# Two convolution blocks on one core: the stacks' projection with one product per shifted stack, the centre stack in fp16 parts, loads released by parts, and the block convolution's odd taps in another bank

## The chip, the cores and the metric

The kernel is written by hand in Bass and runs on one core of a Trainium2 chip. The time is the device time of one execution in microseconds (us), from the first to the last instruction plus what little lies around it; lower is better. Beside it stand the engines by their short names: PE (TensorE, matrix products; its weight loads are PEld), DVE (VectorE), ACT (ScalarE), POOL (GpSimd) and SP (SyncE, which issues all DMAs here).

## The reference, cut to what matters

```python
# layer 0: x is (8, 128, 128, 128)
s = concat([x shifted up, x shifted down, x shifted left, x shifted right, x], axis=1)      # 5 stacks of 128 channels
y = dwconv1x1(s, w1, b1) + dwconv3x3(s, w2, b2, dilation 8) + dwconv3x3(s, w3, b3, dilation 12)
x = conv1x1(y, w4, b4) + x                                # 640 channels to 128
# layer 1
o = silu(dwconv3x3(einsum('bihw,io->bohw', x, lin1_w) + lin1_b, dw_w) + dw_b)
s = einsum('bcl,cd->bld', o, fc_in_w)                     # 32 features a pixel
y1 = mamba2(s, weights 0); y2 = flip(mamba2(flip(s), weights 1))
o = (y1 + y2) @ fc_out_w
g = sigmoid(conv1x1(batchnorm(o), conv4_w, conv4_b))
return g * x + x
```

`mamba2` projects s to z, x, B, C and a step dt, runs a causal convolution of four taps and a silu over x, B and C, and then a linear recurrence over the 16384 pixels, whose output is gated by silu(z) and normalised.

## The kernel before

**Channel stage.** For each of 128 channels the image lies with 32 blocks of 4 rows on the 128 partitions, and the dilated convolutions of all five stacks are products with banded (Toeplitz) matrices in fp16 parts (high and low), 15 passes. Stacks 0 to 3 (`four_stacks`) go to banks that DVE (rows 0 and 1) and ACT (rows 2 and 3) copy out; the centre stack (`center_stack`) goes to two banks that ACT copies to `y4`. SP stores stacks 0 to 3 to `stack_spill`, the edge columns' corrections to `edge_spill`, and the centre to `center_spill`. Its loop, one channel a turn: load the planes and taps of channel ch+2 (`load_channel`), then the stores of channel ch (`store_half` twice, `store_rest`); DMAs of one queue are issued in this order.

**Pixel stage.** The image is walked in tiles of 4 rows (T = 512 pixels, 32 tiles a batch, 8 batches). `run` writes the order out: in step t of batch b, every engine does its part of front tiles t, t-1, .. t-4 (the layer-0 projection `pointwise` of tile t-1, `lin` of t-2, the depthwise block convolution of t-4, `fc` of t-4) and of the scan of the batch before (`g`, and its second half `z` one step later). Batch 0 has the front alone; batches 1 to 7 carry front and scan; after them come a scan without front (with statistics, called the tail below) and a last pass. Steps 6 to 25 of a batch are a hardware loop with two steps a turn, the others are written out. An engine waits only by semaphores that others raise.

The names that the steps of the change touch:
- `pointwise` (PE, L1306 to L1321): five 128x128 products into `conv_bank` (bank 0). Stacks 2 and 3 are shifted by one column, so each is two products, one over 127 columns of each row and one over the wrapped column (4 columns a tile). Operands are float32. Part 0 (stacks 4 and 0) waits until all seven loads of the tile have landed; part 1 (stacks 1, 2, 3) waits for `correct` on POOL.
- `load_y` (SP, L514 to L522): seven DMAs, issued after `x1_done` of tile t-1, that is after DVE's `take_conv` (L1010) has taken the bank with bias and shortcut.
- `begin_block_conv` (ACT, L790 to L799) and `block_conv` (DVE, L1020 to L1038): nine taps in two running sums; ACT writes taps 0 and 1, DVE adds 2 to 8, even ones in bank 6, odd ones in SBUF (`chain`). The sum of tap 7 goes to `acc_odd`.
- `lin` writes `misc_bank` (bank 1), ACT's `take_lin` (L780) reads it; then `fc` (L1338) writes it, ACT's `late` (L813) and DVE's `rest_of_s` (L1044, raises `sl_done`) read it.
- `squares` (ACT L839), `norm` (DVE L1140 and L1142, the sum of squares and its epsilon), `normed` (POOL L706 and L708).

ACT's order in a step with both parts is: decays (L834, with a table load), inputs (L819 and L821, with a table load), squares L839, inputs L826 and L829, `smooth` L806, `take_lin` L780, `take_y` L844, `late` L813, borders L788 and L789, `begin_block_conv` L798 twice.

## Time and profile before

| | us |
|---|---|
| median of three runs | 6567.02 (6566.49 to 6568.94) |
| the profiled execution | 6578.6, its span 6576.9 |
| granted PE clock, mean | 0.936 of full speed |
| busy: PE, DVE, ACT, POOL | 5765.0, 4580.8, 3554.8, 2384.6 |
| channel stage | to about 1404 |
| batch 0 (front alone) | about 1427 to 1850 |
| batches 1 to 7 | about 1850 to 5500 |
| tail (scan and statistics) | to about 6050 |
| last pass | to the end |

Busy shares are means over stages with different limits, so each stage is read by itself: the windows give busy time of each engine in a stretch, the timeline gives the start and length of each instruction, and the distance between two starts of the same line is the length of a step. A PE instruction's busy time overlaps the next one's, so what a product costs is the distance from its start to the next start.

### The profile page before, as it was taken

To read this page: it belongs to the slowest core of one execution; us is meant where nothing else is said; L and a number is where in the kernel's file an instruction comes from. 1 tells how busy PE (TensorE), PEld (TensorE's weight loads), DVE (VectorE), ACT (ScalarE), POOL (GpSimd) and SP (SyncE) were. 2 spreads that over 40 slices of the span, in tenths; PEclk is the share of its full clock that TensorE was granted. 3 is DMA by queue.
4 is the path that set the end of the run, shared out by engine and by line. 5 is a ranking of instruction groups with operands and counts; after the bars stand their busy time and mean duration, and the time that the engine had idled before them with its cause. 6 is when DMAs were issued, how large, how long until landed. Compare 5 with 4: busy or idle time off the path is not lost.

```text
span 6576.9 us, 242737 instructions
## 1 busy us (share of the span) xinstructions
PE 5765.0 (88%) x89252; PEld 3189.0 (48%) x89252; DVE 4580.8 (70%) x8970; ACT 3554.8 (54%) x5626; POOL 2384.6 (36%) x3353
## 2 busy tenths in 40 slices
PE   8999999976679969969969988996996997998666
PEld 4444444432246646646646655664664664554222
DVE  4555555535569969969978986996996997776433
ACT  4555555533256646646656655664664664443555
POOL 0000000000046636636646655664663663554000
PEclk9999999988789989989989998998998998999888
DMA  7999999977646646646646655664664664665999
GB/s 281 334 334 335 332 336 336 333 262 167 154 140 184 181 123 183 187 120 188 184 122 183 183 160 145 186 185 125 184 184 120 183 182 144 183 181 166 388 426 411
DMA packets 851837, 1435.81 MB, mean 218 GB/s; under 512 B 106384, under 2 KB 550640, under 8 KB 792944
## 3 DMA queue, kind: packets, MB, share of 16 engines
q1 hardware_dynamic: 851440, 1430.90, 68.3%
q8 instruction: 203, 3.33, 0.2%
q14 instruction: 194, 1.59, 0.1%
HBM read 865.37 MB, written 565.19 MB: 218 GB/s over the span
## 4 chain that ended last, share of the span: by engine, by line
PE 33%; DVE 17%; issue 9%; DMA 9%; ACT 8%; DVEq 1%; SPq 1%; POOL 1%; ACTq 0%; POOLq 0%
DVE arena L1116 4%; PE bank L1370 4%; DMA result<-arena 3%; PE bank L1361 3%; DMA arena<-in_x 3%; PE bank L1316 2%; PE bank L1313 2%; PE bank L1421 2%; PE bank L1320 2%; PE bank L1314 2%; DMA arena<-y_spill 2%; PE bank L1329 2%; PE bank L1318 2%; ACT L834 2%; DVE bank L1033 2%
## 5 line engine op out<-in xcount | busy, mean ns | idle before, releaser
L1262 PE MATMUL bank<-arena 32*128 32x512 f16 x15360 | 880.1, 375 | 19.8 <-DVE arena L966 10.3
L1033 DVE SCALAR_TENSOR_TENSOR bank<-arena,dww,bank 128x512 f32<-128x512 f32 x1024 | 763.2, 745 | 35.1 <-ACT bank L798 35.1
L806 ACT ACTIVATE arena<-arena,dwb 128x512 f32<-128x512 f32 x256 | 184.9, 722 | 1101.9 <-DVE arena L1038 1101.9
L1033 DVE SCALAR_TENSOR_TENSOR arena<-arena,dww 128x512 f32<-128x512 f32 x768 | 772.3, 1006 | 0.0
L974 DVE TENSOR_SCALAR arena<-bank 128x512 f32<-128x512 f32 x512 | 329.7, 686 | 635.3 <-PE bank L1262 635.3
L706 POOL TENSOR_TENSOR rs<-ssq,minus_half 128x8 f32<-128x8 f32 x256 | 518.8, 2026 | 435.9 <-DVE ssq L1142 431.6
L698 POOL TENSOR_TENSOR arena<-arena 128x512 f32<-128x512 f32 x256 | 324.1, 1266 | 934.5 <-DVE arena L1128 934.5
L1262 PEld LDWEIGHTS bank<-arena 32*128 32x128 f16 x15360 | 371.4, 91 | 516.1 <-issue 107.8
L1116 DVE SCALAR_TENSOR_TENSOR arena<-arena,bank 128x64 f32<-128x64 f32 x2048 | 572.5, 280 | 68.4 <-PE bank L1409 3.6
L758 ACT ACTIVATE arena<-bank 128x512 f32<-128x512 f32 x512 | 276.5, 592 | 525.8 <-PE bank L1262 525.8
L658 POOL MEMSET arena<- 128x780 f32 x2 | 1.5, 747 | 1403.6 <-SPq L511 1403.6
L1275 PE MATMUL bank<-arena 32*32 32x512 f16 x15360 | 468.6, 375 | 0.0
L1361 PE MATMUL bank<-arena,wbc_h 128*64 128x512 f16 x3072 | 435.3, 394 | 18.9 <-DVE arena L1128 1.6
L1536 PE MATMUL bank<-arena,wfin 128*128 128x512 f32 x512 | 315.7, 775 | 153.6 <-DMA arena<-y_spill 145.8
L701 POOL TENSOR_TENSOR arena<-arena 128x512 f32<-128x512 f32 x256 | 392.0, 1531 | 20.1
L1370 PE MATMUL bank<-wtok_h,arena 128*128 128x128 f16 x6144 | 389.3, 220 | 0.0
L1219 DVE SCALAR_TENSOR_TENSOR arena<-arena 128x512 f32<-128x512 f32 x256 | 172.5, 690 | 297.8 <-ACT arena L893 163.9
L1313 PE MATMUL bank<-arena,w 128*128 128x512 f32 x512 | 294.5, 658 | 97.4 <-DMA arena<-in_x 96.4
L1370 PEld LDWEIGHTS bank<-wtok_h,arena 128*128 128x128 f16 x6144 | 345.5, 98 | 55.1 <-issue 55.1
L1338 PE MATMUL bank<-arena,fcdt 128*48 128x256 f32 x1024 | 180.2, 430 | 213.5 <-ACT arena L806 200.3
L834 ACT ACT_TABLE_LOAD x248 | 318.2, 1283 | 56.2 <-PE bank L1398 39.9
L819 ACT ACT_TABLE_LOAD x256 | 328.4, 1283 | 4.6
(226 smaller groups left out, 12330.7 us busy)
## 6 DMA issues: line engine op xcount, KB each, us to landing
stack_spill<-arena SPq DMA_DIRECT2D x256, 1024.0 KB, 4.0
arena<-stack_spill SPq DMA_DIRECT2D x257, 512.0 KB
arena<-s_spill SPq DMA_DIRECT2D x1024, 128.0 KB
arena<-stack_spill SPq DMA_DIRECT2D x514, 192.0 KB
arena<-y_spill SPq DMA_DIRECT2D x72, 1024.0 KB, 9.7
arena<-center_spill SPq DMA_DIRECT2D x257, 256.0 KB
arena<-in_x SPq DMA_DIRECT2D x257, 256.0 KB
arena<-in_x_planes SPq DMA_DIRECT2D x128, 512.0 KB, 6.0
```

The costliest lines, as they stand in the source:

```text
L701: pool.tensor_tensor(yz[:], ysum[:], zs[:], ALU.mult).then_inc(yz_done, 1)
L706: pool.tensor_tensor(rs[:], ssq[:], half[:], ALU.pow).then_inc(rs_done, 1)
L819: act.activation(Bs[:], pb[0][:], ACT.Silu, bias=cbB[:, 0:1], scale=1.0 / WSCALE).then_inc(bs_done, 1)
L834: act.activation(Lm.rearrange("p d m t -> p (d m t)"), ex_bank[:], ACT.Exp).then_inc(l_done, 1)
L974: dve.tensor_scalar(ya[ch.slot][:, hb * HB:(hb + 1) * HB, r, :], bank[r][:].rearrange("p (b w) -> p b w", w=W), 1.0 / WSCALE, None, ALU.mu ...
L1033: dve.scalar_tensor_tensor(rows(acc_odd) if j == 7 else sum_j, block_source(u, j), dww[:, j:j + 1], sum_j, ALU.mult, ALU.add).then_inc(dw_ ...
L1116: dve.scalar_tensor_tensor(dst, own[:, k, :], pd[g.slot][:, k:k + 1], pb[2 + k % 2][:, o:o + DI], ALU.mult, ALU.add).then_inc(h_done, 1)
L1262: ins = mm(bank[r][:], tw[g, j * TG:j * TG + 4 * MB], xx[g, bs, XB + COFF[j]:XB + COFF[j] + W], start=n == 0, stop=n == len(work) - 1)
L1275: ins = mm(bank[4 + hb][q * MB:(q + 1) * MB, :], tw[g, j * TG + 4 * MB:(j + 1) * TG], xx[g, hb * HB:(hb + 1) * HB, XB + COFF[j]:XB + COFF[ ...
L1313: mm(out, w4[:, 4, :], y[:, 4], start=True, stop=False)
L1361: ins = mm(pb[k][dir_rows(d), :], wbc_h[:, hw, d, k * DS:(k + 1) * DS], s4[g.slot][d][:, hs_, :], start=n == 0, stop=n == 2)
L1370: ins = mm(pb[2 + m // 2][:, o:o + P], s4[g.slot][d][:, hs_, m * P:(m + 1) * P], wtok_h[:, hw, d, :], start=False, stop=m % 2 + d == 2 and ...
```

## The change

1. PE, `pointwise`: the right and left stacks get buffers with one word more in front or behind, so that the shifted read is one product of 512 columns each (L1373, L1374); the wrapped column is written by POOL's `correct` at the place from which the shifted read takes it. The centre stack is one float32 product no more, but three fp16 products (high by high, high by low, low by high; L1368).
2. For that the channel stage stores the centre stack in fp16 parts: POOL's new `split_center` copies `y4` (128x1024, float32) to fp16 and subtracts, and SP's centre store waits for it. All stacks are scaled by `YSCALE` = 0.25, `w4` by its inverse.
3. SP: the seven loads of a tile are released in three parts: stack 0 and the centre after PE's part 0 of tile t-1 (`first_done`), stacks 1, 2 and 3 after its part 1 (`conv_done`), then the x1 store and the load of x after `x1_done`. Shapes of the loads stay.
4. ACT and DVE: the odd taps' running sum lies in `misc_bank` instead of SBUF. ACT's second L798 (now L852) waits for `sl_done` of the tile whose `fc` result lay in that bank, and PE's `lin` for tap 7.
5. The epsilon moves from DVE (L1142) to POOL.

```diff
         y4 = [wk([P, B, W]) for k in range(2)]
+        y4p = [wk([P, B, 2, W], F16) for k in range(2)]
...
-        chain = [bank[6][:], wk([P, T])]
+        chain = [bank[6][:], misc_bank[:]]
...
-                sp.wait_ge(out_act, ch.count(7))
+                sp.wait_ge(y4_split, ch.count(2))
                 sp.sem_inc(passed, 1)
-                sp.dma_start(s4_c[ch.c], y4[ch.slot].rearrange("p b w -> p (b w)")).then_inc(ya_stored[ch.slot], 16)
+                sp.dma_start(s4_c[ch.c], y4p[ch.slot].rearrange("p b h w -> p (b h w)").bitcast(F32)).then_inc(ya_stored[ch.slot], 16)
...
+            def load_first(n):
+                sp.dma_start(yt[n.slot][:, 0, 0:T - W], st_t[n.b, :, 0, n.i, W:T]).then_inc(y_loaded[n.slot], 16)
+                sp.dma_start(yt[n.slot][:, 0, T - W:T], st_t[n.b, :, 0, n.i, 0:W]).then_inc(y_loaded[n.slot], 16)
+                sp.dma_start(ycw[n.slot], s4_t[n.b, :, :, n.i, :]).then_inc(y_loaded[n.slot], 16)
             def load_y(n):
...
+                sp.dma_start(yt[n.slot][:, 1, W:T], st_t[n.b, :, 1, n.i, 0:T - W]).then_inc(y_loaded[n.slot], 16)
+                sp.dma_start(yt[n.slot][:, 1, 0:W], st_t[n.b, :, 1, n.i, T - W:T]).then_inc(y_loaded[n.slot], 16)
+                sp.dma_start(yrl[n.slot], st_t[n.b, :, 2:4, n.i, :]).then_inc(y_loaded[n.slot], 16)
+            def load_x(n):
                 sp.dma_start(xt[n.slot], x_d[n.b, :, bass.ds(n.i * T, T)]).then_inc(y_loaded[n.slot], 16)
...
+                if n:
+                    if u:
+                        sp.wait_ge(first_done, u.count())
+                        sp.sem_inc(passed, 1)
+                    load_first(n)
+                    if u:
+                        sp.wait_ge(conv_done, u.count())
+                        sp.sem_inc(passed, 1)
+                    load_y(n)
                 if u:
                     sp.wait_ge(x1_done, u.count())
                     sp.sem_inc(passed, 1)
                     sp.dma_start(x1_d[u.b, :, bass.ds(u.i * T, T)], x1[u.slot][:]).then_inc(x1_stored[u.slot], 16)
-                if t and (not t.known or t.c < NT):
-                    load_y(t.next(1))
+                if n:
+                    load_x(n)
...
+            def split_center(ch):
+                pool.wait_ge(ya_stored[ch.slot], ch.back(2).dma(4))
+                pool.sem_inc(passed, 1)
+                pool.wait_ge(out_act, ch.count(7))
+                pool.sem_inc(passed, 1)
+                pool.tensor_copy(y4p[ch.slot][:, :, 0, :], y4[ch.slot]).then_inc(y4_split, 1)
+                pool.wait_ge(y4_split, ch.count(2, 1))
+                pool.sem_inc(passed, 1)
+                pool.tensor_tensor(y4p[ch.slot][:, :, 1, :], y4[ch.slot], y4p[ch.slot][:, :, 0, :], ALU.subtract).then_inc(y4_split, 1)
...
             def normed(g):
-                pool.wait_ge(sum_done, g.count(2))
+                pool.wait_ge(sum_done, g.count())
                 pool.wait_ge(yt_done, g.back(1).count())
-                pool.tensor_tensor(rs[:], ssq[:], half[:], ALU.pow).then_inc(rs_done, 1)
-                pool.wait_ge(rs_done, g.count())
+                pool.tensor_tensor(rs[:], ssq[:], eps[:], ALU.add).then_inc(rs_done, 1)
+                pool.wait_ge(rs_done, g.count(2, 1))
+                pool.tensor_tensor(rs[:], rs[:], half[:], ALU.pow).then_inc(rs_done, 1)
+                pool.wait_ge(rs_done, g.count(2))
...
                     for j in range(2):
+                        if j == 1:
+                            act.wait_ge(sl_done, t.at(4).count())
                         act.activation(chain[j].rearrange("p (r w) -> p r w", w=W), block_source(u, j), ACT.Copy,
                                        scale=dww[:, j:j + 1]).then_inc(begun, 1)
...
+            link(dve.tensor_scalar(w4[:], w4[:], 1.0 / YSCALE, None, ALU.mult))
+            link(dve.tensor_copy(w4c_h[:, 0], w4[:, 4, :]))
+            link(dve.tensor_tensor(w4c_h[:, 1], w4[:, 4, :], w4c_h[:, 0], ALU.subtract))
...
-                dve.wait_ge(sum_done, g.count(2, 1))
-                dve.tensor_scalar(ssq[:], ssq[:], DI * 1e-5, None, ALU.add).then_inc(sum_done, 1)
...
-                        mm(out, w4[:, 4, :], y[:, 4], start=True, stop=False)
-                        mm(out, w4[:, 0, :], y[:, 0], start=False, stop=False)
+                        for n, (hw, hs_) in enumerate(((0, 0), (0, 1), (1, 0))):
+                            mm(out.rearrange("p (r w) -> p r w", w=W), w4c_h[:, hw, :], yc[u.slot][:, :, hs_, :], start=n == 0, stop=False)
+                        mm(out, w4[:, 0, :], y[:, 0], start=False, stop=False).then_inc(first_done, 1)
...
-                        mm(out[:, :, 0:W - 1], w4[:, 2, :], y[:, 2, :, 1:W], start=False, stop=False)
-                        mm(out[:, :, W - 1:W], w4[:, 2, :], y[:, 2, :, 0:1], start=False, stop=False)
-                        mm(out[:, :, 1:W], w4[:, 3, :], y[:, 3, :, 0:W - 1], start=False, stop=False)
-                        mm(out[:, :, 0:1], w4[:, 3, :], y[:, 3, :, W - 1:W], start=False, stop=True).then_inc(conv_done, 1)
+                        mm(out, w4[:, 2, :], yr[u.slot][:, 1:T + 1], start=False, stop=False)
+                        mm(out, w4[:, 3, :], yl[u.slot][:, 0:T], start=False, stop=True).then_inc(conv_done, 1)
...
                     pe.wait_ge(sl_done, t.at(5).count())
+                    pe.wait_ge(dw_chain, t.at(4).count(8, 6))
```

How it moves the instructions, at the places that the prediction speaks of. First ACT, in the hardware loop of a batch with both parts, the end of one step and the begin of the next, before (bank6 and bank1 are the banks of the even taps and of `misc_bank`; the names behind "waits" are the semaphores):

```order
L813 ACTIVATE arena<-bank1 112x256 [waits s_stored0]
L788 ACTIVATE arena<-arena 128x130 [waits o1_done]
L789 ACTIVATE arena<-arena 128x130
L798 ACTIVATE bank6<-arena,dww 128x512 [waits dw_chain,halo_done]
L798 ACTIVATE arena<-arena,dww 128x512
L833 ISA [waits m_done]
L834 ACT_TABLE_LOAD
```

and the same place now:

```order
L867 ACTIVATE arena<-bank1 112x256 [waits s_stored0]
L840 ACTIVATE arena<-arena 128x130 [waits o1_done]
L841 ACTIVATE arena<-arena 128x130
L852 ACTIVATE bank6<-arena,dww 128x512 [waits dw_chain,halo_done]
L852 ACTIVATE bank1<-arena,dww 128x512 [waits sl_done]
L887 ISA [waits m_done]
L888 ACT_TABLE_LOAD
```

The second one writes a bank and carries a wait; all of ACT's next step stands behind it.

Then SP in the same loop, from the x1 store to the loads of the next tile, before:

```order
L545 ISA [waits x1_done]
L545 DMA x1_spill<-arena 128x512
L517 DMA arena<-stack_spill 128x384
L519 DMA arena<-stack_spill 128x128
L520 DMA arena<-stack_spill 128x2x512
L521 DMA arena<-center_spill 128x4x128
L522 DMA arena<-in_x 128x512
L535 ISA [waits ynT_done]
```

and now:

```order
L529 ISA [waits first_two_stacks_done]
L529 DMA arena<-stack_spill 128x384
L530 DMA arena<-stack_spill 128x128
L531 DMA arena<-center_spill 128x4x128
L535 ISA [waits conv_done]
L535 DMA arena<-stack_spill 128x384
L537 DMA arena<-stack_spill 128x2x512
L573 ISA [waits x1_done]
L573 DMA x1_spill<-arena 128x512
L540 DMA arena<-in_x 128x512
L553 ISA [waits ynT_done]
```

The stacks' loads stand ahead of the x1 store and behind waits for PE; only the load of x is still behind DVE. (L517 and L519, and now L530 and L536, are the same shapes for stacks 0 and 1; one of each is shown, and the rows that only set up an address are left out.)

## Rows read from the trace of the kernel before

**Rows 1.** Windows: PE, PEld, DVE, ACT, POOL busy; PE clock, DMA share, GB/s
```profile
100.00:1400.00 1300.00, 1291.11 (x34912) 603.47 (x34900) 678.47 (x1450) 686.41 (x1088) 0.00 (x0) 1.00 0.91 333
1500.00:1800.00 300.00, 199.75 (x517) 85.01 (x515) 167.84 (x257) 89.75 (x181) 19.71 (x100) 0.81 0.69 165
2060.00:2180.00 120.00, 118.27 (x1626) 72.72 (x1626) 111.04 (x214) 80.03 (x131) 76.63 (x108) 1.00 0.65 184
```

**Rows 2.** Timeline of PE, two steps of batch 1 (start, length, instruction)
```profile
2097.14 1.08 PE L1313 MATMUL bank<-arena,w 128*128 128x512 f32 x2
2098.06 1.02 PE L1314 MATMUL bank<-arena,w 128*128 128x512 f32 x2
...
2101.04 1.01 PE L1318 MATMUL bank<-arena,w 128*128 128x508 f32 x2
2101.89 0.28 PE L1319 MATMUL bank<-arena,w 128*128 128x4 f32 x2
2102.03 1.10 PE L1320 MATMUL bank<-arena,w 128*128 128x508 f32 x2
2102.96 0.28 PE L1321 MATMUL bank<-arena,w 128*128 128x4 f32 x2
...
2110.80 1.51 PE L1370 MATMUL bank<-wtok_h,arena 128*128 128x128 f16 x24
2112.15 1.08 PE L1313 MATMUL bank<-arena,w 128*128 128x512 f32 x2
...
2126.66 1.08 PE L1313 MATMUL bank<-arena,w 128*128 128x512 f32 x2
```

**Rows 3.** Timeline of ACT, the same two steps
```profile
2108.53 0.71 ACT L798 ACTIVATE arena<-arena,dww 128x512 f32<-128x512 f32 x1
...
2113.61 0.63 ACT L839 ACTIVATE arena<-arena 128x512 f32<-128x512 f32 x1
```

**Rows 4.** Timeline of DVE, the same two steps
```profile
2099.85 0.69 DVE L1140 TENSOR_REDUCE ssq<-arena 128x8 f32<-128x512 f32 x1 [0.96 <-ACT arena L839]
...
2100.92 0.69 DVE L1096 TENSOR_TENSOR arena<-arena 128x512 f32<-128x512 f32 x1 [0.18 <-issue]
...
2108.63 0.42 DVE L1044 TENSOR_TENSOR arena<-bank,arena 112x256 f16<-112x256 f32 x1
...
2114.27 0.69 DVE L1140 TENSOR_REDUCE ssq<-arena 128x8 f32<-128x512 f32 x1 [0.23 <-ACT arena L839]
```

**Rows 5.** Costliest groups, all stages: DVE's taps, and one of POOL
```profile
L1033 DVE SCALAR_TENSOR_TENSOR bank<-arena,dww,bank 128x512 f32<-128x512 f32 x1024 | 763.2, 745 | 35.1 <-ACT bank L798 35.1
L1033 DVE SCALAR_TENSOR_TENSOR arena<-arena,dww 128x512 f32<-128x512 f32 x768 | 772.3, 1006 | 0.0
...
L701 POOL TENSOR_TENSOR arena<-arena 128x512 f32<-128x512 f32 x256 | 392.0, 1531 | 20.1
```

**Rows 6.** Timeline of PE: first and 32nd tile of batch 0, and two steps between
```profile
1426.78 2.05 PE L1313 MATMUL bank<-arena,w 128*128 128x512 f32 x2 [23.02 <-DMA arena<-in_x]
...
1723.69 0.64 PE L1338 MATMUL bank<-arena,fcdt 128*48 128x256 f32 x4 [0.83 <-issue]
...
1732.85 1.09 PE L1338 MATMUL bank<-arena,fcdt 128*48 128x256 f32 x4 [2.26 <-ACT arena L806]
...
1785.43 2.04 PE L1313 MATMUL bank<-arena,w 128*128 128x512 f32 x2 [4.04 <-DMA arena<-in_x]
```

**Rows 7.** Windows of batch 0: two neighbouring stretches
```profile
1720.00:1725.00 5.00, 3.74 (x15) 1.67 (x14) 0.96 (x2) 1.32 (x4) 0.30 (x2) 1.00 0.92 304
1725.00:1731.00 6.00, 5.59 (x16) 2.38 (x15) 5.19 (x9) 1.49 (x3) 0.33 (x3) 1.00 0.46 55
```

**Rows 8.** Timeline of the channel stage: DVE, SP, PE
```profile
717.10 0.17 DVE L952 TENSOR_TENSOR mid_w<-arena 128x5 f32<-128x5 f32 x1 [0.22 <-DMA arena<-in_traw]
...
719.48 0.33 SPq L494 DMA_DIRECT2D center_spill<-arena  x1
...
722.76 1.48 PE L1262 MATMUL bank<-arena 32*128 32x512 f16 x24
```

More of the change, by code:

```diff
@@ L42 @@
 WSCALE = 1024.0
+YSCALE = 0.25
+GAP = 2
 CREDIT = 128
@@ L195, in program @@
         cbias = sb("cbias", [P, 1])
+        w4c_h = sb("w4c_h", [P, 2, C], F16)
+        eps = sb("eps", [P, M * 2])
         half = sb("minus_half", [P, M * 2])
@@ L246, in program @@
         ed = [wk([P, B, NE]) for k in range(2)]
+        y4p = [wk([P, B, 2, W], F16) for k in range(2)]
         reset(0)
         work_all = arena[:, 0:18 * T]
-        yt = [arena[:, 18 * T + k * 7 * T:18 * T + k * 7 * T + 5 * T].rearrange("p (s t) -> p s t", t=T) for k in range(2)]
-        xt = [arena[:, 18 * T + k * 7 * T + 5 * T:18 * T + k * 7 * T + 6 * T] for k in range(2)]
+        y_at = [18 * T + k * 7 * T for k in range(2)]
+        yt = [arena[:, y_at[k]:y_at[k] + 2 * T].rearrange("p (s t) -> p s t", t=T) for k in range(2)]
+        yr = [arena[:, y_at[k] + 2 * T:y_at[k] + 3 * T + 1] for k in range(2)]
+        yl = [arena[:, y_at[k] + 3 * T + 1:y_at[k] + 4 * T + 2] for k in range(2)]
+        yrl = [arena[:, y_at[k] + 2 * T:y_at[k] + 2 * T + 2 * (T + GAP)].rearrange("p (s t) -> p s t", t=T + GAP)[:, :, 0:T] for k in range(2)]
+        yc = [arena[:, y_at[k] + 5 * T:y_at[k] + 6 * T].bitcast(F16).rearrange("p (r h w) -> p r h w", h=2, w=W) for k in range(2)]
+        ycw = [arena[:, y_at[k] + 5 * T:y_at[k] + 6 * T].rearrange("p (r w) -> p r w", w=W) for k in range(2)]
+        xt = [arena[:, y_at[k] + 6 * T:y_at[k] + 7 * T] for k in range(2)]
         y_past = [arena[:, 18 * T + k * 7 * T:18 * T + (k + 1) * 7 * T].rearrange("p (b t) -> p b t", t=T) for k in range(2)]
@@ L541, in step @@
                 u = t and t.on(1)
+                n = t.next(1) if t and (not t.known or t.c < NT) else None
+                if n:
[7 more added lines that the diff above has]
+                    load_y(n)
                 if u:
@@ L576, in lead_in @@
             def lead_in(t):
+                load_first(t)
                 load_y(t)
+                load_x(t)
             def load_past(g):
@@ L653, in _ @@
             pool.tensor_copy(ident_h[:], ident[:]).then_inc(prep, 1)
+            pool.memset(eps[:], DI * 1e-5).then_inc(prep, 1)
+            pool.wait_ge(prep, 18)
             pool.wait_ge(ready, 1)
+            def split_center(ch):
[7 more added lines that the diff above has]
+                pool.tensor_tensor(y4p[ch.slot][:, :, 1, :], y4[ch.slot], y4p[ch.slot][:, :, 0, :], ALU.subtract).then_inc(y4_split, 1)
+            with pool.Fori(0, C // 2) as v:
+                for k in range(2):
+                    split_center(Chan(v, k))
             pool.wait_ge(a_end, 1)
@@ L837, in squares @@
                 act.wait_ge(yz_done, g.count())
-                act.wait_ge(sum_done, g.back(1).count(2))
+                act.wait_ge(sum_done, g.back(1).count())
                 act.activation(ysq[:], yz[:], ACT.Square).then_inc(ysq_done, 1)
@@ L1307, in pointwise @@
                 if u:
[L1308 to L1309 removed]
+                    y, out = yt[u.slot], conv_bank[:]
                     if part == 0:
```

34 lines of the change are left out of this document (16 added, 18 removed).

## The prediction

> **What bounds the kernel now.** I read the windows by stage first. The channel stage is PE: 1291 of 1300 us, with DVE and ACT at about half [rows 1]. Batch 0 is not: PE is busy 200 of 300 us at a granted clock of 0.81, and its first product of a tile waits for the loads, whose last is x [rows 1, 6]. Batches 1 to 7 have PE at 118.3 and DVE at 111.0 of 120 us, full clock [rows 1]; there the question is which chain closes. The timeline of PE gives the step: from 2097.14 to 2126.66 are two steps, 29.52 us, so 14.76 each, but they are 15.01 and 14.51 [rows 2], and DVE waits 0.96 and 0.23 us for ACT's squares before L1140 [rows 4]. So PE's own work is about 14.5 us a step, and a chain over ACT and DVE of nearly that length ends now and then later. Tail and last pass have nothing of this change on their path (the tail's POOL adds one short instruction, in a chain with slack beside full PE), I cost them at nothing.
>
> **PE in a step with both parts.** Costs are distances between starts [rows 2]. Removed: the float32 centre product, 2098.06 - 2097.14 = 0.92. Added: three fp16 products over 512 columns. The nearest fp16 row has 24 products over 128 columns in 2112.15 - 2110.80 = 1.35, so 0.225 for 512 columns, three 0.68. That is -0.24. Removed: two 4-column products, 0.14 and, at the second, the gap to the next start of the same kind, 0.14. The product between them takes 2102.96 - 2102.03 = 0.93 where the one before it takes 0.85: -0.08. Sum -0.6 us a step (0.5 to 0.7).
>
> **Odd taps on DVE.** Three of the eight taps have both tensors in SBUF, 1006 ns against 745 with one in a bank [rows 5]: -0.78 us a step of DVE busy. Two of the three (taps 3 and 5) stand ahead of L1140, where DVE already waits for ACT [rows 4], so what they give makes that wait longer and moves nothing. The third, tap 7, stands behind it and runs at the bank's price already. POOL's sums run beside the first two; they may shorten (L701 has 1531 ns, [rows 5]), also ahead of ACT's squares, which ACT reaches by its own queue. The Trainium skill (SBUF — State Buffer, the section on the doors to the memory) says that a DVE instruction with two SBUF inputs and a POOL instruction that reads SBUF exclude each other for their whole length. The dear and the cheap row agree with it; if DVE's busy time were the bound, the rule would promise 0.78 us a step, and that is no part of my sum.
>
> **Epsilon moved.** From L1140 to L1096 DVE takes 2100.92 - 2099.85 = 1.07 us [rows 4]; without L1142 and its wait for L1140 the next start comes after one 512-element instruction, 0.65. So -0.42 on DVE's chain. POOL pays about 0.3 for it, ahead of a transpose that PE reaches about 0.7 us later; it is hidden, and if that slack is gone it costs some 0.1 a step.
>
> **The new wait is the step's new bound.** ACT's second tap now waits for DVE's L1044 (`sl_done`), and all of ACT's next step is queued behind it. That closes a ring of one step: ACT second tap to squares, 2113.61 - 2108.53 = 5.08, squares to L1140, 2114.27 - 2113.61 = 0.66 [rows 3, 4], L1140 to L1044, 2108.63 - 2099.85 = 8.78, less 0.42, so 8.36, L1044 itself 0.42 and about 0.1 until a waiter starts [rows 4]. Sum 14.62 us. Before, ACT began its second tap at 2108.53, ahead of L1044 at 2108.63, so this is a real wait. PE alone would need 14.5 - 0.6 = 13.9, so the ring decides: 14.62 against 14.76, -0.14 a step. Of the 31 distances between the 32 tiles of a batch, 28 have this form: 7 x 28 x 0.14 = -27. In the first three of a batch no block convolution runs yet and PE is alone, so -0.6 counts: 7 x 3 x 0.6 = -12. Bounds for the ring: the waiter's start adds 0.05 to 0.2 and the moved epsilon gives 0.35 to 0.45, so 14.55 to 14.8; 0 to -41 us.
>
> **`lin`'s new wait** for tap 7 costs nothing: PE's products ahead of it already wait for DVE instructions behind tap 7.
>
> **Batch 0.** 31 distances from 1426.78 to 1785.43 are 11.57 us a tile [rows 6]. The loads' shapes stay, they are released some us earlier. A lower bound for a tile is the chain ACT, DVE, ACT, PE, by the two `fc` products with a wait for ACT between them: 1732.85 - 1723.69 = 9.16, so at most 31 x 2.4 = 75 us. The upper bound is nothing: the DMA share is 0.69 on average, and neighbouring stretches have 0.92 at 304 GB/s and 0.46 at 55 GB/s [rows 1, 7], that is, the queue is never empty, and part of the loads runs slowly whoever waits. I take a third, -25: the slow part can now start while PE works on the tile and run beside fast transfers. The Trainium skill (DMA: Bandwidth & Descriptors, latency and other measured facts) says that a row pitch in HBM of 2 MiB, which the stacks have, lowers a copy's rate to 164 from 207 GB/s. By it the slow part is a matter of layout, which this change leaves, and batch 0 would give nothing; the total would be 25 us higher. Here rows at 304 and 55 GB/s stand side by side, which pitch alone doesn't tell.
>
> **Channel stage.** `split_center` gives POOL, idle until now, a copy of 1024 elements a partition and a subtraction of as many. The nearest row is a two-input sum over 512, 1531 ns, beside DVE, so the subtraction is at most 3.1; a pass at half its price a word for the copy, and both at two thirds of it when nothing disturbs, gives 3.1 to 5.3 for the pair; I take 3.5. PE does not read it. What is queued behind it is SP: the centre store, at 719.48 now [rows 8], and behind that the next channel's planes and taps. The taps land just in time already (DVE waits 0.22 at 717.10), but their chain reaches PE only through ACT's copies ahead of the second half's products (722.76, [rows 8]), with 1 to 2 us between, and they land in a queue that is less full. So nothing a channel, and once, at the end of the stage, where nothing hides it, +3.5 us. The weights' three preparations on DVE fall into a wait for the first loads.
>
> **Sum.** -27 - 12 - 25 + 3.5 = -60 us. The profiled execution took 6578.6, so 6518.6; the median of the runs is 11.6 lower, 6567.0, and the prediction is made for it: 6507 us.
>
> **Rivals.**
> 1. *The new wait doesn't bind*, because DVE reaches L1044 earlier than I count. Then PE (13.9 to 14.2) sets the step, -0.6 to -0.8 less than now: 7 x 28 x 0.6 = -118, with the rest -151 at most; about 6440. For it: PE and the ring lie only 0.7 us apart. Against: every link of the ring is busy time without a gap. Chance 0.13.
> 2. *SP's queue in the channel stage makes it slower.* If POOL needs 5.3 us instead of 3.5, planes and taps are issued 1.8 us later still; ACT's and DVE's copies come later than PE's second half by the difference over the slack. It decides from about 4.6 us on; at 5.3 it is 0.7 us a channel, 126 channels: +88, so -60 + 88 = +28, 6595 us. For it: DVE's wait at 717.10, PE without slack in this stage. Against: DMA share 0.91 leaves a little room, and nothing else runs on POOL. Chance 0.1.
> 3. *The new ring eats the gain* (14.76 or more a step) and batch 0 gives nothing, as with the slow loads: only the first steps remain, -12 + 3.5: 6558, within the noise. Chance 0.1.
> 4. My forecast, ring at 14.55 to 14.75 and batch 0 between 0 and -60: 6475 to 6540. Chance 0.67.
>
> **Numbers.** A difference under 0.2% (13 us) can't be told from none by a measurement of this kernel, so faster means under 6554, slower over 6580. Faster: cases 1 and 4, 0.8; same 0.1; slower 0.1. The range 6450 to 6556 takes in case 4 and its neighbours on either side, most of 3 and the nearer end of 1.
>
> **What would show it.** In the profile after: a step of 14.6 in batches 1 to 7, both steps of a turn alike; ACT's second tap with idle time of about 0.5 before it, ended by DVE's L1044 of now; DVE with 1 to 2 us idle ahead of the sum of squares; PE with some 0.5 us idle a step; 10 to 11.5 us a tile in batch 0; the channel stage at 10.7 us a channel and its end some 3.5 us later. Steps under 14.3, or a channel over 10.8, would make the prediction wrong.

## The result, and the profile after

| | before | after |
|---|---|---|
| median (lowest to highest), four runs each on one chip | 6567.98 (6566.49 to 6571.74) | 6532.67 (6523.03 to 6542.66) |
| span of the profiled execution | 6576.9 | 6540.9 |

The ratio is 0.9946, 95% interval 0.9928 to 0.9963: 35 us less, where 60 less had been forecast (6507; range 6450 to 6556). The time lies in the range, but mostly because two larger misses cancel. First products of four tiles in the timeline of TensorE (PE) after the change, which answer to [rows 6]; in order the first and the last tile of batch 0, the first of batch 1 and the last of batch 7:

```profile
1499.49 1.01 PE L1368 MATMUL bank<-arena,w4c_h 128*128 128x512 f16 x2 [25.26 <-DMA arena<-in_x]
...
1797.06 0.81 PE L1368 MATMUL bank<-arena,w4c_h 128*128 128x512 f16 x3 [0.17 <-DMA arena<-in_x]
...
1874.08 0.81 PE L1368 MATMUL bank<-arena,w4c_h 128*128 128x512 f16 x3
...
5473.66 0.82 PE L1368 MATMUL bank<-arena,w4c_h 128*128 128x512 f16 x3
```

The kernel before has 1426.78, 1785.43, 1864.11 and 5508.27 in these places. The differences of these numbers, beside the terms of the prediction:

| stretch | before | after | change | predicted |
|---|---|---|---|---|
| start to first product (channel stage) | 1426.8 | 1499.5 | +72.7 | +3.5 |
| batch 0 | 437.3 | 374.6 | -62.7 | -25 |
| batches 1 to 7 | 3644.2 | 3599.6 | -44.6 | -39 |
| the rest of the span | 1068.6 | 1067.2 | -1.4 | 0 |
| sum | 6576.9 | 6540.9 | -36.0 | -60.5 |

**Batches 1 to 7.** Three timelines of the changed kernel, against [rows 2 to 4]: PE's first product of three steps, ACT's second tap and squares, DVE's sum of squares and its scaled sums (L1101 was L1044):

```profile
2102.94 0.81 PE L1368 MATMUL bank<-arena,w4c_h 128*128 128x512 f16 x3
...
2117.52 0.81 PE L1368 MATMUL bank<-arena,w4c_h 128*128 128x512 f16 x3
...
2132.11 0.81 PE L1368 MATMUL bank<-arena,w4c_h 128*128 128x512 f16 x3
```
```profile
2099.88 0.69 ACT L852 ACTIVATE bank<-arena,dww 128x512 f32<-128x512 f32 x1 [0.37 <-DVE arena L1101]
...
2104.95 0.63 ACT L893 ACTIVATE arena<-arena 128x512 f32<-128x512 f32 x1
...
2114.45 0.69 ACT L852 ACTIVATE bank<-arena,dww 128x512 f32<-128x512 f32 x1 [0.46 <-DVE arena L1101]
```
```profile
2105.61 0.69 DVE L1197 TENSOR_REDUCE ssq<-arena 128x8 f32<-128x512 f32 x1 [1.87 <-ACT arena L893]
...
2114.00 0.42 DVE L1101 TENSOR_TENSOR arena<-bank,arena 112x256 f16<-112x256 f32 x1
```

Every step inside the hardware loop is 14.58 now, and the ring can be followed through the rows: second tap 2099.88, squares 2104.95 (5.07 later), sum of squares 2105.61 (0.66), scaled sums 2114.00 (8.39), second tap 2114.45 (0.45), 14.57 in all. ACT's wait, DVE's longer wait and the even steps are those forecast. Outside the loop they are not all even: in each of the seven batches the 27th distance between two tiles is 15.9 to 18.0 us, where the kernel before has 14.6 to 14.9 (see e6 and e8).

**Channel stage.** Windows of PE, PEld, DVE, ACT, POOL over 1300 us, with PE's clock, DMA share and GB/s (against the first line of [rows 1]), and the waits of that stretch (us in total, times, longest):

```profile
100.00:1400.00 1300.00, 1244.42 (x33328) 578.89 (x33324) 807.30 (x1390) 661.18 (x1041) 369.26 (x231) 0.99 0.87 319
```
```profile
DVE mid_w L1009 <- DMA arena<-in_traw: 211.6, 102, 2.9
...
ACT arena L800 <- DVE arena L1014: 70.3, 59, 2.7
...
PE bank L1317 <- ACT arena L809: 46.6, 24, 2.2
```

PE did 47 us less of work in the stretch. Of the 127 distances between the last product groups of two channels, 103 are as before (10.6 to 10.9, one 11.1), 16 are 13.05 to 13.11 and 8 are 14.66 to 14.79, irregularly. In all 24 long ones PE is idle for 2.1 to 2.2 us. The two kinds differ by the clock, as the windows of one of each show:

```profile
405.94:418.99 13.05, 10.76 (x313) 4.99 (x299) 8.36 (x13) 5.78 (x10) 3.16 (x2) 1.00 0.96 330
496.40:511.12 14.72, 12.42 (x312) 5.58 (x298) 8.32 (x13) 5.77 (x10) 3.17 (x2) 0.88 0.95 351
```

In the second, PE's granted clock fell to about half, the lower of its two levels (1.2 and 2.4 GHz), for some 3 us behind the idle time, and the 60 products there took 5.10 us instead of 3.43. So the stage lost 24 x 2.25 us by the wait and 8 x 1.65 by the clock, 67 us. The first kind of channel in the timeline (L507 is the centre store, L487 and L492 the loads of planes and taps; DVE L1009, L1011 and L1014 prepare the taps, L1021 and L800 split planes and taps):

```profile
402.84 0.33 SPq L507 DMA_DIRECT2D center_spill<-arena  x1
403.57 0.35 SPq L487 DMA_DIRECT2D arena<-in_x_planes  x1
404.25 0.35 SPq L492 DMA_DIRECT2D arena<-in_traw  x1
...
409.67 0.17 DVE L1009 TENSOR_TENSOR mid_w<-arena 128x5 f32<-128x5 f32 x1 [2.46 <-DMA arena<-in_traw]
409.80 1.04 POOL L694 CAST arena<-arena 128x1024 f16<-128x1024 f32 x1 [7.19 <-ACT arena L814]
409.87 1.15 DVE L1011 TENSOR_TENSOR mid_t<-mid_mask,mid_w 128x160 f32<-128x160 f32 x1
...
411.02 2.13 POOL L697 TENSOR_TENSOR arena<-arena 128x1024 f16<-128x1024 f32 x1 [0.18 <-POOL arena L694]
411.05 2.28 DVE L1014 TENSOR_TENSOR arena<-arena,mid_t 128x160 f32<-128x160 f32 x1
...
413.36 0.87 ACT L800 ACTIVATE arena<-arena 128x800 f16<-128x800 f32 x1 [2.64 <-DVE arena L1014]
...
414.14 1.07 ACT L809 ACTIVATE arena<-bank 128x512 f32<-128x512 f32 x2
...
415.26 1.04 PE L1317 MATMUL bank<-arena 32*128 32x512 f16 x16 [2.13 <-ACT arena L809]
```

The taps were issued behind the centre store and landed 5.42 us later (404.25 to 409.67). POOL began to split the centre stack 0.13 us after their first use: the next two small DVE operations took 1.15 and 2.28 us, 0.325 in the mean before. Their ends follow POOL's (L1014 ends at 413.33, L697 at 413.15). ACT's L800 waits for them, ACT's eviction L809 is queued behind L800, and PE waits 2.13 us for the bank. That is a chain of two links, lateness and collision.

The trace says when it costs something. From 50 us on, L1014 took over 2 us, beside POOL's subtraction, in just the 24 long channels. In the 101 others, where the taps were waited for up to 2.5 us and L1014 met at most the cast (1.0 to 1.2 us), PE waited 0.4 us in all (gaps over 0.3 us). The repeat a0 has 28 such channels, e2 24 and e4 30, with the same division. So lateness of this size alone costs nothing. The experiments ask what brings the collision.

### The profile page after: what moved, and what is told of

Read it like the earlier page. It is cut to its first block, busy times and chain, and to the rows that moved or that the text cites. A ratio compares the mean times of both kernels' runs of the same rounds, so it can differ in the third digit from the quotient of the medians.

```text
span 6540.9 us, 243461 instructions
## 1 busy us (share of the span) xinstructions
PE 5678.5 (87%) x88484; PEld 3020.8 (46%) x88484; DVE 4501.6 (69%) x8717; ACT 3567.2 (55%) x5626; POOL 2688.1 (41%) x3866
## 4 chain that ended last, share of the span: by engine, by line
DVE 21%; PE 20%; ACT 13%; issue 12%; DMA 8%; DVEq 2%; POOL 1%; SPq 1%; ACTq 1%; POOLq 0%
DVE arena L1173 6%; DMA result<-arena 4%; ACT L888 3%; PE bank L1503 3%; DVE bank L1090 3%; DVE arena L1090 2%; ACT L873 2%; DMA arena<-in_x 2%; PE bank L1424 2%; ACT arena L875 2%; DMA arena<-y_spill 2%; DVE arena L1157 2%; DVE arena L1163 2%; PE bank L1415 2%; DVE arena L1179 2%
## 5 line engine op out<-in xcount | busy, mean ns | idle before, releaser
L1090 DVE SCALAR_TENSOR_TENSOR bank<-arena,dww,bank 128x512 f32<-128x512 f32 x1536 | 1057.8, 751 | 35.0 <-ACT bank L852 35.0
L1317 PE MATMUL bank<-arena 32*128 32x512 f16 x15360 | 894.8, 379 | 73.3 <-ACT arena L809 53.1
L747 POOL TENSOR_TENSOR arena<-arena 128x512 f32<-128x512 f32 x256 | 324.9, 1269 | 847.2 <-DVE arena L1185 847.2
L694 POOL CAST arena<-arena 128x1024 f16<-128x1024 f32 x128 | 135.8, 1061 | 1036.3 <-ACT arena L814 1016.9
L809 ACT ACTIVATE arena<-bank 128x512 f32<-128x512 f32 x512 | 275.4, 589 | 504.1 <-PE bank L1317 504.1
L1197 DVE TENSOR_REDUCE ssq<-arena 128x8 f32<-128x512 f32 x256 | 175.1, 684 | 425.0 <-ACT arena L893 425.0
L757 POOL TENSOR_TENSOR rs<-rs,minus_half 128x8 f32<-128x8 f32 x256 | 425.4, 1662 | 20.1
L852 ACT ACTIVATE bank<-arena,dww 128x512 f32<-128x512 f32 x512 | 348.2, 690 | 81.8 <-DVE arena L1101 73.6
L1424 PE MATMUL bank<-wtok_h,arena 128*128 128x128 f16 x6144 | 391.1, 221 | 0.0
L755 POOL TENSOR_TENSOR rs<-ssq,eps 128x8 f32<-128x8 f32 x256 | 142.4, 556 | 570.5 <-DVE ssq L1197 570.5
L1383 PE MATMUL bank<-arena,lin 128*128 128x512 f32 x512 | 293.9, 657 | 80.1 <-DVE arena L1090 79.9
L750 POOL TENSOR_TENSOR arena<-arena 128x512 f32<-128x512 f32 x256 | 326.2, 1274 | 20.1
```

What stands on the lines that cost most here:

```text
L747: pool.tensor_tensor(ysum[:], t1[:], t2[:], ALU.add).then_inc(ysum_done, 1)
L750: pool.tensor_tensor(yz[:], ysum[:], zs[:], ALU.mult).then_inc(yz_done, 1)
L757: pool.tensor_tensor(rs[:], rs[:], half[:], ALU.pow).then_inc(rs_done, 1)
L852: act.activation(chain[j].rearrange("p (r w) -> p r w", w=W), block_source(u, j), ACT.Copy, scale=dww[:, j:j + 1]).then_inc(begun, 1)
L1090: dve.scalar_tensor_tensor(rows(acc_odd) if j == 7 else sum_j, block_source(u, j), dww[:, j:j + 1], sum_j, ALU.mult, ALU.add).then_inc(dw_ ...
L1317: ins = mm(bank[r][:], tw[g, j * TG:j * TG + 4 * MB], xx[g, bs, XB + COFF[j]:XB + COFF[j] + W], start=n == 0, stop=n == len(work) - 1)
```

## Experiments

Each kernel was timed beside runs of the kernel before on the same chip. The chips differ: the kernel before has medians of 6577.51 (e1 to e4), 6580.61 (a0, e5 to e7) and 6561.13 (e8 to e11). So ratios are compared, and lengths of stretches only within a set.

| label | median | ratio to before (95%) | first product | batch 0 | batches 1 to 7 | step |
|---|---|---|---|---|---|---|
| changed kernel | 6532.67 | 0.9946 (0.9928, 0.9963) | 1499.5 | 374.6 | 3599.6 | 14.58 |
| e1_center_store_late | 6485.37 | 0.9850 (0.9836, 0.9864) | 1429.3 | 386.9 | 3604.3 | 14.58 |
| e2_pool_after_taps | 6563.60 | 0.9980 (0.9970, 0.9990) | 1497.9 | 389.2 | 3599.8 | 14.58 |
| e3_center_f32 | 6499.92 | 0.9877 (0.9862, 0.9891) | 1427.9 | 391.1 | 3615.6 | 14.58 |
| e4_odd_taps_sbuf | 6555.70 | 0.9969 (0.9960, 0.9978) | 1509.4 | 385.0 | 3595.1 | 14.28/14.39 |
| a0_repeat | 6570.15 | 0.9981 (0.9968, 0.9994) | 1513.9 | 380.5 | 3600.3 | 14.58 |
| e5_pool_after_next_taps | 6689.56 | 1.0168 (1.0155, 1.0182) | 1632.1 | 384.1 | 3604.2 | 14.58 |
| e6_late_store_late_loads | 6514.00 | 0.9902 (0.9887, 0.9917) | 1430.2 | 422.8 | 3590.4 | 14.58 |
| e7_late_store_taps_sbuf | 6463.99 | 0.9827 (0.9814, 0.9841) | 1430.5 | 385.1 | 3581.5 | 14.28/14.40 |
| e8_early_loads_batch0_only | 6419.37 | 0.9787 (0.9773, 0.9800) | 1429.2 | 366.7 | 3550.6 | 14.28/14.39 |
| e9_x_load_first | 6432.26 | 0.9810 (0.9796, 0.9823) | 1428.8 | 361.0 | 3568.8 | 14.28/14.40 |
| e10_epsilon_on_dve | 6458.27 | 0.9844 (0.9830, 0.9857) | 1429.5 | 370.4 | 3588.2 | 14.43/14.55 |
| e11_loads_1024 | 6444.53 | 0.9826 (0.9812, 0.9839) | 1429.8 | 377.5 | 3566.4 | 14.28/14.40 |

### The channel stage: e1, e2, e3, e5

**e1**: SP issues a channel's centre store behind the next channel's loads.

```diff
-                    load_channel(Chan(v, k + 2))
-                    store_channel(Chan(v, k))
+                    load_channel(Chan(v, k + 3))
+                    store_center(Chan(v, k))
+                    store_channel(Chan(v, k + 1))
```

> The changed kernel, but in the channel stage SP issues the centre store of a channel behind the next channel's two loads instead of ahead of them (it still waits for POOL's two operations). Theory (the loads of planes and taps stood behind POOL's split in SP's queue, so the taps came late and then met POOL on the way): the wait of DVE's first tap operation for in_traw falls from 211.6 us in all to under 20 us, the taps are prepared before POOL begins, channels take 10.6 to 10.9 us again instead of 10.8 to 14.7, the first pointwise product comes at about 1432 instead of 1499.5 and the time is about 6466 us (ratio to the kernel before 0.985). Rival (the 13 us channels come from POOL's two-input operation itself, wherever the loads stand): the channel stage stays within 15 us of what it was, about 6520 us.

DVE's taps and POOL in the timeline of e1:

```profile
406.40 0.15 DVE L1016 TENSOR_TENSOR mid_w<-arena 128x5 f32<-128x5 f32 x1
406.59 0.33 DVE L1018 TENSOR_TENSOR mid_t<-mid_mask,mid_w 128x160 f32<-128x160 f32 x1
...
406.95 0.32 DVE L1021 TENSOR_TENSOR arena<-arena,mid_t 128x160 f32<-128x160 f32 x1
...
409.08 1.04 POOL L701 CAST arena<-arena 128x1024 f16<-128x1024 f32 x1 [7.51 <-ACT arena L821]
```

The first product comes at 1429.3, channels are 10.61 and 10.85 without exception, DVE never waits for `in_traw` and its taps are done 2 us ahead of POOL. POOL's subtraction still takes 2.13 us and still lengthens DVE's split of the planes (1888 ns in the mean, 1213 before), where nobody waits. The theory's number, 6466 on the first chip (0.985), is the one measured.

**e2** and **e5**: POOL waits until DVE has prepared taps, then splits.

> The changed kernel, but POOL begins the split of a channel's centre stack only when DVE has added the centre taps of the next channel, so that its two-input subtraction can't hold DVE's three small operations (1.15 and 2.28 us where 0.33 is usual). SP's order stays as it is. If the collision of POOL and DVE is the cost: DVE's tap operations are all at 0.33, ScalarE's wait of 70 us for them goes, channels under 11.2 us, time about 6475 us. If the queue is the cost: the split now ends later still in the channels whose taps were late, the next loads go out later, and the stage is as long as before or longer: 6530 to 6600 us.

e2 misses its question: `finish` prepares the taps of a channel at the start of the evictions of the one before, so when POOL splits channel ch, DVE is at the taps of ch + 2, and the wait for those of ch + 1 holds nothing. The third tap operation is at 997 ns in the mean (0.9 us in the changed kernel). e2 is a repeat of the changed kernel, and its ratio is that of a0. e5 names the right channel:

```diff
+                if after:
+                    pool.wait_ge(ta_added, Chan(ch.v, ch.k + 2).count(3))
```

> The changed kernel, but POOL begins the split of a channel only when VectorE has added the centre taps of the channel two further on, the ones that it prepares at that time. If POOL's subtraction holding VectorE (third tap operation 0.91 us in the mean, 0.33 undisturbed) is what makes the 13 us channels: all three tap operations at 0.33, ScalarE's wait for them (70 us in all) near zero, channels at 10.6 to 11.1, and the stage 40 to 60 us shorter than that of the changed kernel. If the loads' place in SP's queue is the root: they wait for a split that now begins later still, the taps are awaited for 200 us or more in all, and a ring of taps, split, store, loads and landing (0.9 + 3.4 + 0.7 + 1.4 + about 5 = 11.4 us) sets the channel: no shorter than now.

All three tap operations are undisturbed (326 ns), and the stage is 118 us longer than a0's, most channels at 12.0 to 12.7. The waits of e5 between 100 and 1400:

```profile
DVE mid_w L1014 <- DMA arena<-in_traw: 470.6, 105, 5.2
...
PE bank L1322 <- ACT arena L814: 158.9, 102, 2.2
```

Its ring closes through the transfers: taps issued at 608.83, used at 613.54, POOL from 614.92 to 619.02, store, next taps issued at 620.66. The collision has also moved, to the split of the taps (DVE 2911 ns, 983 before), so e5 takes away one collision and brings another one and more lateness; it doesn't separate them. What separates them is the division of the channels above, and e1, which keeps POOL's split and takes away lateness and cost together. So the collision is the last link, and the place of the loads in SP's queue is the cause.

**e3** undoes the fp16 parts.

> The changed kernel with one part undone: the centre stack is stored as one f32 map behind ScalarE's eviction, POOL does nothing in the channel stage, and the batches use one f32 product for it instead of three of fp16. If POOL's split is the whole cost of the channel stage (by either way): channels at 10.6 to 10.9 us, first pointwise product at about 1430, and, since VectorE and ScalarE's ring sets the step and TensorE is idle for a few tenths in it, steps of batches 1 to 7 stay at 14.59: about 6470 us. If TensorE counts in the step, its product costs about 0.3 us more a step, 7 x 32 x 0.3 = 67 us: about 6535 us.

Channels are regular at 10.61 and 10.85, as in e1. The loop's steps stay at 14.58 with the float32 product, since the ring sets them. The three first steps of batch 1, which PE sets, are 13.39, 13.69 and 13.69 instead of 12.97, 13.43 and 13.42. In the later batches they add 0.8 a batch, some 6 us in all. The span is 13 us longer than e1's, and the median of 6500 lies between the two cases of the expectation; the rest lies in batch 0 (4 us) and in single steps outside the loop, and was in neither case.

**a0** is the changed kernel again.

> The changed kernel, unchanged, on the same chip and beside the same runs of the kernel before as the three others of this set. The run that made POOL wait for the taps named the wrong channel: its wait was for taps that VectorE had prepared ten microseconds earlier, so it was a repeat of the changed kernel but for one instruction, and came out at a ratio of 0.998 where the changed kernel had 0.9946. If that difference is the chip and the irregular channels, this run lies between 0.993 and 0.999; if the wait cost something, at 0.9946 again.

0.9981 (0.9968 to 0.9994): on this chip the change is worth 4 to 21 us, not 35. The first product is at 1513.9 where it had been at 1499.5, with 28 long channels instead of 24, so how often a channel runs into the collision differs from run to run; the runs span 6538.43 to 6587.33 (11 runs), those of e1 6472.62 to 6490.03 (4 runs). The 0.9946 holds for its own runs alone: e2, nearly the same kernel on another chip, has 0.9980.

### The odd taps' bank and the step: e4, e7, e10

**e4** takes the odd taps back to SBUF.

```diff
-        chain = [bank[6][:], misc_bank[:]]
+        chain = [bank[6][:], wk([P, T])]
...
-                        if j == 1:
-                            act.wait_ge(sl_done, t.at(4).count())
...
-                    pe.wait_ge(dw_chain, t.at(4).count(8, 6))
```

> The changed kernel with one part undone: the odd taps of the block convolution are summed in SBUF again, and ScalarE's second tap and TensorE's projection no longer wait for that bank. If the ring through the bank sets the step (second tap, squares, sum of squares, scaled sums, second tap: 14.59): ScalarE's 0.37 to 0.46 us of waiting ahead of its second tap goes, VectorE's chain instructions cost 1006 ns instead of 751 three times in a step where POOL reads beside it, and the step comes out between 14.2 and 14.5: time 6440 to 6515 us. If the bank was worth its ring (VectorE's own work is the bound without it): the step is 14.7 or more, time 6550 us or more. The channel stage and batch 0 stay within their run-to-run spread.

The steps are 14.28 and 14.39, as the ring theory has it, but the time was not: 6555.7 is only 8 us under e2, the repeat on the same chip. The channel stage has 30 long channels (24 in e2), and the seven batches gained 5 us where 0.25 a step had promised some 40. Single steps outside the loop had grown, up to 19.2 (17.8 in e2).

**e7** has e1 and e4 together.

> e1_center_store_late and e4_odd_taps_sbuf together. Sums of what each did: the channel stage ends at about 1402 and the first product comes at 1430 (-68 us against the changed kernel), steps of batches 1 to 7 at 14.28 and 14.39 by turns instead of 14.58, of which e4 kept only 5 us in 3600 since stretches at the ends of the loops grew. So 6475 to 6485 us, a ratio to the kernel before of 0.984 to 0.985. If the irregular steps at the loops' ends (15 to 18 us) come from the channel stage's lateness, they don't come back and it is 6450.

0.9827, a little better than the first case (0.984 to 0.985); the long steps stayed.

**e10** gives VectorE the epsilon back, in e7.

> e7_late_store_taps_sbuf with one more part undone: epsilon is added by VectorE again, behind the sum of squares, instead of by POOL. This tests what bounds the step when the odd taps are in SBUF: VectorE is idle for 0.5 to 0.7 us of 14.34 there (ahead of the sum of squares). If VectorE is the bound, its added operation on 128x8 (0.1 to 0.2 us with its wait) comes in full: steps of 14.45 to 14.55, 25 to 45 us more in all, 6490 to 6510 us. If ScalarE or a ring past VectorE is the bound, the step stays at 14.34 and the time at 6464.

The added operation takes 0.17, and the steps are 14.43 and 14.55, 0.15 longer:

```profile
2102.83 0.69 DVE L1200 TENSOR_REDUCE ssq<-arena 128x8 f32<-128x512 f32 x1 [0.24 <-ACT arena L896]
2103.55 0.17 DVE L1202 TENSOR_SCALAR ssq<-ssq 128x8 f32<-128x8 f32 x1
```

So the added operation counts nearly in full. But VectorE is not busy without a gap: it still waits for ACT's squares ahead of its sum (0.24 here, 0.47 and 0.73 in e7). What sets the step with the odd taps in SBUF is again a ring over both engines, as e7 shows, first ACT (L865 is `smooth`, L898 the squares), then DVE (L1100 is what `smooth` waits for):

```profile
2107.82 0.72 ACT L865 ACTIVATE arena<-arena,dwb 128x512 f32<-128x512 f32 x1 [3.83 <-DVE arena L1100]
...
2116.66 0.63 ACT L898 ACTIVATE arena<-arena 128x512 f32<-128x512 f32 x1
...
2122.12 0.72 ACT L865 ACTIVATE arena<-arena,dwb 128x512 f32<-128x512 f32 x1 [3.86 <-DVE arena L1100]
```
```profile
2117.32 0.69 DVE L1202 TENSOR_REDUCE ssq<-arena 128x8 f32<-128x512 f32 x1 [0.47 <-ACT arena L898]
...
2121.28 0.69 DVE L1100 TENSOR_TENSOR arena<-arena,bank 128x512 f32<-128x512 f32 x1
```

`smooth` to squares 8.84, squares to sum 0.66, sum to L1100 3.96, L1100 to `smooth` 0.84: 14.30. The epsilon lies between the sum and L1100; the dear taps 3 and 5 lie ahead of the sum, where DVE waits anyway, and cost nothing here either.

Against e9 and e11, which ran on the same chip and differ from e7 in their loads alone, the batches 1 to 7 of e10 are 19 to 22 us longer; the ratio to e7 gives +11, with intervals of 9 on either side. Both are below the 25 to 45 expected.

### Batch 0 and the loads: e6, e9, e11, e8

**e6**: e1 with all loads of a tile behind x1, as before the change.

> The kernel with the late centre store (e1_center_store_late), with the other part of the change undone: all loads of a tile are issued when its x1 is done, as in the kernel before, and none after its first or last products. If the earlier release made batch 0 shorter (374.6 us from its first product to that of batch 1 in the changed kernel, 386.9 in e1, 437.3 before): 425 to 440 us here, about 6530 us in all. If the merged loads and products did it: 385 to 395 us, time within 5 us of e1 (6485). In batches 1 to 7 the loads have a whole step of 14.58 us, and nothing changes by either.

Batch 0 is 422.8 long. On the same chip it is 380.5 in a0, 384.1 in e5 and 385.1 in e7, which all release the loads by parts: that is worth 38 to 42 us. The rest of the change (merged products and loads, fp16 parts, taps) would be 14 of the 437.3, but that compares two chips and is no more than their spread. And batches 1 to 7 were 10 to 14 us *shorter* than in a0 and e5; in the first two no step is over 14.8, where e1 has 15.1 to 17.8. Nobody had expected early loads to cost anything there.

**e8** follows that up: e7 with early loads in batch 0 alone.

```diff
+                    early = isinstance(t.b, int) and t.b == 0
+                    if early:
...
+                    if not early:
+                        load_first(n)
+                        load_y(n)
```

> e7_late_store_taps_sbuf, but a tile's loads are released by parts in batch 0 only and go out behind x1 in the other batches. In e1, the batches 1 to 7 took 444.6 to 450.7 us from first to last product, with single steps of 15.9 to 18 us at the ends of the loops; with late loads (e6) 444.1 to 445.5, and without such steps. If the early loads bring those steps by what they meet there, the seven batches and their gaps are 10 to 15 us shorter and the time is about 6451 us (ratio 0.981). If the instructions of the loops' ends do it, whatever is loaded, it is e7's 6464.

It is the fastest kernel, 0.9787, and its batches 1 to 7 are 16 to 18 us shorter than those of e9 and e11 on the same chip. By the ratios it is 26 us under e7, where 10 to 15 had been expected. The longest step of its batch 1 is 14.71, where e7 has 15.5, 17.5, 15.2 and 17.4. Waits of PE between 1900 and 5330 that nothing in the profile ends, first in e7, then all of them in e8:

```profile
PE bank L1489 <- issue: 13.7, 11, 1.9
PE bank L1387 <- issue: 6.4, 6, 1.1
PE bank L1419 <- issue: 6.3, 5, 2.8
PE bank L1373 <- issue: 3.0, 3, 1.2
PE bank L1444 <- issue: 3.0, 6, 1.3
```
```profile
PE bank L1392 <- issue: 6.4, 6, 1.1
```

e7 has 33 us of them, e8 has 6.4 (L1387 and L1392 are the same line, `lin`). Those of `lin` stand behind the last tile of a batch in both. The other 26 us of e7 stand in steps outside the hardware loop, among the first six distances of a batch or from the 27th on. In the eleven traces with early loads in batches 1 to 7 the 27th is over 15 us in every batch (in e10 in five of seven); in the kernel before, e6 and e8 it is 14.9 at most. So early loads bring the long steps. In some of them the clock adds to the idle time: the 27th of batch 1 in e7 is 3.2 us longer than a regular one, 1.65 of it idle, at a mean granted clock of 0.90. The trace has a transfer of the instruction queue in such a stretch (e1, 2198 to 2206):

```profile
q1 hardware_dynamic: 1539, 1.76, 91.4%
q8 instruction: 1, 0.02, 0.7%
```

That the code of the next stretch comes late behind the loads fits this, but no run separates it: e8 has transfers of that queue there too (5 packets between 2150 and 2190) and no such idle time.

**e9** issues the load of x ahead of the store of x1, in e7.

> e7_late_store_taps_sbuf, but SP issues the load of x ahead of the store of x1 instead of behind it (both wait for x1_done). In batch 0 the wait that TensorE ends last is for in_x (34 us between 1450 and 1730 in e7). If the place in the queue counts, batch 0 is shorter by up to 0.55 us of issue and the 256 KB of the store in front of it a tile, 10 to 25 us in all: 6440 to 6454 us. If the load waits for the transfer ring as a whole (all that is in flight), nothing changes: within 3 us of e7. Batches 1 to 7 are the same either way.

Between 1520 and 1720, PE waited for `in_x` 27.9 us in e7 and not at all in e9:

```profile
PE bank L1397 <- ACT arena L866: 52.6, 21, 3.6
```

What PE waits for in batch 0 is ACT now, so little is left to win: 361.0 against 366.7 and 370.4 of e8 and e10, which have e7's loads there and ran on the same chip. It is 6 to 9 us, one trace each; e7's 385.1 came from another chip and is no measure.

**e11** issues the loads of 1536 bytes a partition as 1024 and 512.

> e7_late_store_taps_sbuf, but each load of three rows of 512 bytes (1536 bytes a partition) is issued as two, of 1024 and 512 bytes: same bytes, two more issues a tile on SP (about 0.5 us each). In batch 0 the DMA engines were busy at 0.46 while they moved 55 GB/s in stretches, and at 0.92 at 304 GB/s in others. If pieces of 1536 bytes are what is slow, batch 0 falls from 385 us (first product to first product) to 330 to 360: 6410 to 6440 us. If they aren't, two more issues cost what they take or nothing: 6460 to 6485.

Nothing is gained: the ratio is that of e7 (0.9826 and 0.9827), and batch 0 is 377.5, 7 to 11 longer than in e8 and e10, with two more issues a tile on SP.

## Why the prediction was right, and where it wasn't

**The ring of one step**: right, link by link; 14.57 by the rows, 14.62 forecast. Its price is now known from the other side too: without the bank the step is 14.33 (e4, e7, e8), set by the ring of `smooth`, squares and sum of squares (e7, e10). So the bank takes 0.25 a step against having the other edits alone. The -0.78 us of VectorE's busy time moved nothing, as said: it went into the wait ahead of L1197 (1.87). The Trainium skill (SBUF — State Buffer, on the doors to the memory) has the exclusion that makes a tap in SBUF dear; the rows agree (751 ns for all taps now, 745 and 1006 before), and still the dear taps are the faster choice here, because they need no wait.

**First three steps**: right (12.97, 13.43, 13.42 against 13.56, 14.02, 14.01; 0.6 each).

**The total of batches 1 to 7**, -44.6 where -39 was forecast, is partly luck. The first three steps gave -12 and the 20 distances inside the loop -26 (0.19 each, 0.14 forecast). The other eight of a batch gave +4 instead of some -8, by the long 27th. The gaps between the batches, which the sum left out, gave -10.

**Rival 1** named what e4 did, and its price was wrong: without the binding wait I had PE set the step at 13.9 to 14.2, but a second ring over ACT and DVE does, at 14.33.

**Batch 0**: the mechanism was right, the term mis-sized: -63 where -25 was taken. The lower bound of 9.16 a tile, though read from one pair of `fc` products, held as a mean: the changed kernel averages 9.60 over the 31 distances, e8 9.29 and e9 9.14 (single tiles go under 8, as they did before). What failed is "I take a third" of the 75 us above that bound, on the ground that slow stretches of 55 GB/s go on whoever waits. The kernel reached 61 of the 75, and the rate between 1500 and 1800 rose from 165 [rows 1] to 198 GB/s. The slow stretches don't come from the pieces of 1536 bytes (e11); what makes them stays open. The prediction also worked out a case of no gain in batch 0 from the Trainium skill (DMA: Bandwidth & Descriptors, latency and other measured facts), which gives 164 against 207 GB/s for copies between tensors in HBM at a row pitch of 2 MiB. Here the layout is unchanged and 63 us were won, so the pitch did not decide.

**Channel stage**: this is the step that failed. "So nothing a channel" was said of a queue that I had read correctly: the centre store waits for POOL, planes and taps are behind it, and the taps landed just in time. The split took what I took for it (1.04 + 0.25 + 2.13 = 3.4 us, 3.5 forecast), and 3.5 was below my own threshold of 4.6. Two things made it cost 65 to 70 us all the same. The slack of "1 to 2 us" was counted as if the late operations kept their length, but a tap operation that comes 2.4 us late or more meets POOL's subtraction and takes 2.28 instead of 0.33. (Lateness without this collision was harmless up to 2.4 us, so the slack itself was not overrated. But a delay of up to 3.5 against a slack of 1 to 2 did not give "nothing" by its own numbers either.) I used the exclusion for the pixel stage and left it out here, on the ground that nothing else runs on POOL. And the cost is not spread evenly: 103 channels pay nothing, 16 pay 2.25 us, and 8 pay 3.9, since the granted clock falls behind their idle time as well; the sum had no term for that. Rival 2 had the place and nearly the price (+88), at a chance of 0.1, but not the cause: it asked for a split of over 4.6 us, and its 5.3 does not follow from its rows, which give at most 3.1 + 1.55 = 4.65.

So the total came into the range by -38 in batch 0 against +69 in the channel stage, which is luck. By the ratio of a0 (0.9981) or e2 it would have been 6554, at the edge of the range and no clear gain. The sign held because batch 0 and batches 1 to 7 together gave more than the channel stage took.

## What to carry to other kernels

When a wait moves behind an operation of another engine, look at what is queued behind that wait, and in which order it could stand otherwise. Here moving one DMA issue behind two loads was worth 0.0130 of the time (e1 against e2, a repeat of the changed kernel on the same chip), or 0.0096 against the changed kernel's own ratio.
Slack that a late operation seems to have must be counted with the length that it has at its new time, beside what runs there then.
A buffer that saves an engine time is worth nothing while that engine waits. The wait that guards it can cost more than it gives, as the bank did here (e7 against e1: 0.0023 of the time, with intervals that overlap a little; 0.25 us a step by the rows). And in this kernel an early release paid where the loads were late and cost elsewhere (e8).

## What the runs showed of the hardware

- A DVE operation of 128x160 with both inputs in SBUF, 0.325 us alone, took 1.15 us beside POOL's cast (1.04) and 2.28 beside its subtraction (2.13): in those rows it ends with POOL's instruction, whatever its own length. DVE's split of the taps (0.98) took 2.91 in e5, and there POOL's subtraction grew too, from 2.14 to 2.85.
- In the channel stage of the changed kernel PE was idle for 2.1 to 2.2 us in 24 channels. In 8 of them its granted clock then fell to the lower level for about 3 us, at a cost of 1.65 us more; in the other 16 it stayed at full speed. In a0 it fell in 10 of 28.
- Loads issued early, into steps that had no need of them, lengthened single steps outside the hardware loop by 1 to 4 us, for the most part as idle time of PE that no semaphore ends.
- The kernel before differs between chips by 19 us (6561.13 and 6580.61), and batch 0 of kernels that are alike in it by some 15 (370.4 in e10, 385.1 in e7, one trace each), so a term of 10 us there needs runs side by side.
